# One attention and feed-forward layer: three PSUM banks in turn for the side work of TensorE, and packed weights loaded at another place in the queue

## The chip, the cores and the metric

The kernel runs on one core of a Trainium2 chip. The metric is the device time of one execution in microseconds (us). Most executions of a kernel agree within 0.3%; the three of this one spread by 1%.

## The reference

A layer over x of 1024 tokens by 256: attention with 16 heads, low-rank projections and rotary positions, then a feed-forward part whose three weight matrices (gate, up: 2048 x 256; down: 256 x 2048) come as packed 4-bit codes with one scale for each 32 values. Each part stands between layer norms.

```python
x = x + layernorm(attn(layernorm(x)))
x = x + layernorm(ffn(layernorm(x)))

# attn
c_kv, x_dq = x @ W_dkv, x @ W_dq                 # 1024 x 128 each
k_rope = rope(x @ W_kr)                          # 1024 x 64, shared by the heads
q_nope, q_rope = x_dq @ W_qc[h], rope(x_dq @ W_qr[h])
k_nope, v = c_kv @ W_uk[h], c_kv @ W_uv[h]       # v: 16 columns a head
score = q_nope @ k_nope.T + q_rope @ k_rope.T    # causal
out = softmax(score / sqrt(16)) @ v
return concat(out) @ W_o

# ffn, Wg, Wu, Wd = LUT[codes] * scales
gelu = tanh(0.79788 * (gate + 0.044715 * gate ** 3)) * gate * 0.5 + gate * 0.5
return (gelu * up) @ Wd.T
```

## The kernel before

Every engine has its program written out by hand, with semaphores between them. TensorE (PE) multiplies fp16 pairs: a product of two numbers, each split in a high and a low part, is three matmuls (`split_mm`, L848, L850 and L852).

The attention part is a loop over 192 steps t. Eight groups n of 4 heads by 512 queries have 4 key blocks (even n) or 8 (odd n), and a block takes 4 steps, one a head. In a step PE writes a shift (the row's negative maximum, L991) and the scores of one head into banks 0 to 3; ScalarE (ACT) makes the exponentials (`exps`, L739), and one block later PE multiplies them with the values (`pv`, L1023) into bank 4.

Around these steps PE does side work for groups to come. It is of five kinds, and tables of numbers (`JOB_STEPS` and others) say at which step each piece stands on every engine:

- a job (`qjob`, number j) projects a query or a key part of two heads: kinds K, A, B, S for j mod 4 = 0 to 3, eight jobs for a group. K is taken out of its bank by ACT in two copies (`lift`, L697 and L701, semaphore `s_kn`), the others by VectorE (DVE) in one multiplication (`turn`, L1304, `s_rs`). GpSimd (POOL) then adds and splits the rotated queries (`rotate`, L522, L525, L531), with ACT's copy `query_hi` (L713) in the middle; `key_low` (L510) does it for the keys, and SyncE (SP) places them by DMA.
- a unit of maxima (`maxima`, L956, 152 of them) is a rough score whose row maximum DVE reduces (L1312, `s_mx`), which gives the shifts.
- a shift transposition (`shift_rows`, L973), once a group, taken out by ACT (L747, `s_mte`).
- a weights job (`wjob`, L928, 24 of them) transposes dequantized weights; ACT takes the high part (L726, L730), DVE then the low one (`wlo`, L1391, L1395, `s_wfr`).
- two rope products (L894) for the keys' shared rotary part.

The chunks of packed weights are 12. For each, SP loads codes (`load_codes`), DVE unpacks them in four operations (`spread`, L1373, L1377, L1380, L1382), POOL multiplies by the scales (`dequant`, L549), and two weights jobs follow. Once, between the `key_low` and the `rotate` with m = 5, POOL takes a maximum over the partitions (`partition_all_reduce`, L607) for the scales; it waits for `scale_maxima` on DVE (step 23).

Before the change the units use banks 5 and 6 in turn, and everything else uses bank 7. `aux_free` makes each user of bank 7 wait until the one before it in `AUX` is out:

```python
i = AUX.index(use)
st, m = AUX[i - 1] if i else ("shift", 0)
```

From step 160 (`STEP0`) on, the attention's output is projected in banks 5 and 6 (`tail`). The feed-forward part follows, 32 iterations over 128 neurons by 512 tokens, and holds no side work of these kinds.

## Time and profile before

| | |
|---|---|
| Time, median of 3 runs | 500.54 us (498.6 to 503.61) |
| Time of the profiled execution | 499.66 us |
| its span, first to last instruction | 497.9 us |
| mean granted clock of TensorE | 0.970 |
| busy: PE, DVE, ACT, POOL | 432.2, 316.1, 228.5, 198.5 us |
| attention steps 0 to 191 | about 50 to 355 us |

Starts are counted from the span's start. A row of the timeline gives start, duration, engine, line, operation, output and inputs, and in brackets how long the engine sat idle before it and what ended that. PE's weight loads are rows of their own (PEld) and overlap its matmuls. The row of a stretch gives its bounds, its length, then the busy time of PE, PEld, DVE, ACT and POOL with the number of instructions, the granted clock of TensorE (1.00 is 2.4 GHz, 0.50 is 1.2 GHz), the DMA share and GB/s.

### The profile page before, as it was taken

How to read it: one execution, taken by the hardware profiler on the slowest of the kernel's cores; microseconds unless marked ns; L12 is line 12 of the kernel's file. 1: busy time of each engine (PE TensorE's matmuls, PEld its weight loads, DVE VectorE, ACT ScalarE, POOL GpSimd, SP SyncE). 2: the span in 40 equal slices, each digit the busy share in tenths (PEclk: the TensorE clock that was granted, in tenths of full speed). 3: DMA queues.
4: the chain of work that ended last, by engine and by line, in shares of the span. 5: the costliest groups of instructions: out<-in, count | busy, mean ns of one | idle time of the engine just before them, and what ended most of it. 6: DMA issues, size and time to landing. Idle time of an engine off the chain costs nothing.

```text
span 497.9 us, 7594 instructions
## 1 busy us (share of the span) xinstructions
PE 432.2 (87%) x2810; PEld 221.9 (45%) x2810; DVE 316.1 (63%) x607; ACT 228.5 (46%) x352; POOL 198.5 (40%) x205
## 2 busy tenths in 40 slices
...
GB/s 216 191 120 87 10 85 1 22 21 0 22 23 21 24 21 44 21 22 22 23 21 23 21 43 44 27 17 1 1 0 2 1 1 1 1 11 12 21 1 43
DMA packets 28148, 16.09 MB, mean 32 GB/s; under 512 B 14160, under 2 KB 27216, under 8 KB 28112
## 3 DMA queue, kind: packets, MB, share of 16 engines
...
q8 instruction: 23, 0.38, 0.3%
q14 instruction: 13, 0.11, 0.1%
...
## 4 chain that ended last, share of the span: by engine, by line
PE 68%; DVE 21%; issue 4%; ACT 3%; POOL 2%; DMA 1%; POOLq 0%; SPq 0%; ACTq 0%; DVEq 0%
PE PS L848 16%; PE PS L850 15%; PE PS L852 15%; DVE MXB L1312 7%; PE PS L1023 5%; PE PS L956 4%; PE PS L991 2%; DVE STG L1304 2%; PE PS L928 2%; DVE RAW L1373 2%; DVE BITS L1377 1%; DMA X<-in_L_attn_x_dram 1%; PE PS L1070 1%; DVE RAW L1382 1%; PE PS L962 1%
## 5 line engine op out<-in xcount | busy, mean ns | idle before, releaser
L739 ACT ACTIVATE PT<-PS,nrm 128x1024 f32<-128x1024 f32 (+3 forms) x96 | 86.2, 901 | 94.7 <-PE PS L1010 72.1
L1312 DVE TENSOR_REDUCE MXB<-PS 128x1 f32<-128x512 f32 (+3 forms) x152 | 93.4, 656 | 26.2 <-PE PS L962 21.3
L956 PE MATMUL PS<-KK,QQ 128*128 128x512 f16 (+3 forms) x192 | 54.4, 336 | 25.9 <-DVE MXB L1312 15.8
L618 POOL TENSOR_TENSOR QQ<-PT,QQ 128x512 f16<-128x512 f32 x32 | 37.0, 1157 | 86.0 <-ACT QQ L839 86.0
L848 PE MATMUL PS<-QQ,KK 128*128 128x512 f16 (+3 forms) x192 | 64.1, 334 | 0.0
L850 PE MATMUL PS<-QQ,KK 128*128 128x512 f16 (+3 forms) x192 | 63.7, 332 | 0.0
L852 PE MATMUL PS<-QQ,KK 128*128 128x512 f16 (+3 forms) x192 | 63.5, 331 | 0.0
L825 ACT ACTIVATE PT<-PS,SM 128x512 f32<-128x512 f32 x32 | 22.0, 688 | 58.7 <-PE PS L852 58.7
L531 POOL TENSOR_TENSOR QQ<-STG,QQ 128x512 f16<-128x512 f32 x32 | 37.0, 1180 | 25.0 <-ACT QQ L713 24.9
L549 POOL TENSOR_TENSOR DQ<-RAW,SG 128x1024 f32<-128x1024 f16 x12 | 23.3, 1944 | 52.2 <-DVE RAW L1382 52.2
L1023 PE MATMUL PS<-PT,V 128*17 128x512 f32 (+3 forms) x384 | 41.0, 501 | 0.0
L956 PEld LDWEIGHTS PS<-KK,QQ 128*128 128x128 f16 x192 | 16.9, 98 | 50.6 <-DVE MXB L1312 35.1
L1525 DVE SCALAR_TENSOR_TENSOR PT<-PT,PS 128x512 f32<-128x512 f32 x32 | 22.0, 687 | 25.4 <-ACT PT L832 25.4
L522 POOL TENSOR_TENSOR STG<-STG 64x512 f32<-64x512 f32 x14 | 18.0, 1286 | 48.8 <-DVE STG L1304 41.6
L848 PE MATMUL PS<-WP,QQ 128*128 128x256 f16 x128 | 34.9, 273 | 1.7 <-POOL QQ L618 1.7
L852 PE MATMUL PS<-WP,QQ 128*128 128x256 f16 x128 | 34.9, 273 | 0.0
L850 PE MATMUL PS<-WP,QQ 128*128 128x256 f16 x128 | 34.9, 273 | 0.0
L1304 DVE TENSOR_TENSOR STG<-PS,CA 128x512 f32<-128x512 f32 x16 | 11.0, 689 | 36.5 <-PE PS L852 36.5
L1521 DVE SCALAR_TENSOR_TENSOR PT<-PT,PS 128x512 f32<-128x512 f32 x32 | 22.0, 688 | 18.6 <-ACT PT L825 17.9
L713 ACT ACTIVATE QQ<-STG 128x512 f16<-128x512 f32 x32 | 18.4, 626 | 27.5 <-POOL STG L525 21.2
L510 POOL TENSOR_TENSOR KST<-STG,KST 128x512 f16<-128x512 f32 x16 | 18.9, 1186 | 28.9 <-ACT STG L701 28.9
L1010 PE MATMUL PS<-identb,maskb 128*128 128x128 bf16 x128 | 28.1, 220 | 0.0
(192 smaller groups left out, 906.4 us busy)
## 6 DMA issues: line engine op xcount, KB each, us to landing
...
```

The lines of the kernel that those rows point to most:

```text
L531: i = nc.gpsimd.tensor_tensor(QQ[:, n % 3, 2 * p + e, 1, :], (a, b)[e], QQ[:, n % 3, 2 * p + e, 0, :], ALU.subtract)
L549: nc.gpsimd.tensor_tensor(DQ[:, q % 2, :].rearrange("p (b k) -> p b k", k=QB), codes, sc.unsqueeze(2).broadcast_to([128, 32, QB]), ALU.mul ...
L618: nc.gpsimd.tensor_tensor(IH[:, k % 3, 1, :], itr[:, k % 2, :], IH[:, k % 3, 0, :], ALU.subtract).then_inc(m_lo, 1)
L739: nc.scalar.activation(PT[:, k % 2, 2 * p:2 * p + 2, 0:w], PS[:, 2 * p:2 * p + 2, 0:w], ACT.Exp, scale=ESC).then_inc(s_ex, 1)
L825: nc.scalar.activation(sq[:, k % 2, :], bank(k % 2), ACT.Square, scale=K3[:, n:n + 1]).then_inc(m_sq, 1)
L848: nc.tensor.matmul(out_, lhs[0], rhs[0], start=start, stop=False, skip_group_check=not check)
L850: nc.tensor.matmul(out_, lhs[0], rhs[1], start=False, stop=False, skip_group_check=not check)
L852: return nc.tensor.matmul(out_, lhs[1], rhs[0], start=False, stop=stop, skip_group_check=not check)
L956: mm = nc.tensor.matmul(PS[:, b, w * i:w * i + w], QQ[:, n % 3, h0 + i, 0, 128 * s:128 * s + 128], KK[:, g % 2, h0 + i, 0, k0:k1], start=( ...
L1010: mm = nc.tensor.matmul(PS[:, h, 0:128], maskb[:, :], identb[:, :], start=False, stop=True)
L1023: mm = nc.tensor.matmul(PS[32 * h:32 * h + DH + 1, 4, start(k):512], V[:, b, HG * g + h, :], PT[:, k % 2, h, 0:512 - start(k)], start=(b = ...
L1312: V_.tensor_reduce(MXB[:, n % 2, part, s, h0:h0 + nh], bank(5 + u % 2, nh * (k1 - k0)).rearrange("p (h t) -> p h t", h=nh), AX.X, ALU.max) ...
```

## The change

One list `AUX` now holds all uses of side work in PE's order, the units and the first shift among them. Up to step 160 they take banks 5, 6 and 7 in turn (`AUX_BANK`), and from there bank 7. `aux_free` waits for the use before it in the same bank, three uses back, by the semaphore of its kind; a unit therefore can wait for a job's, a shift's or a weights job's reader. Jobs 8 and 12 of the start go from banks 7 and 3 to 3 and 4, each behind one more `turn`; DVE's clearing of bank 4 waits for the fourth `lift`. The second half of the shared rotary keys goes out in 8 transfers where there were 12 (for the second buffer whole, 4 transfers of both halves). `load_codes` for chunk q + 2 stands in SP's queue behind the step of the second weights job of chunk q, where it stood behind the step of chunk q's `dequant`; its wait (`s_deq`) is the same. All tables of steps are new. POOL's order is the same, instruction by instruction.

```diff
-        ld_kr = [[sem(f"ld_kr{a}{hf}") for hf in range(2)] for a in range(2)]
+        ld_kr = [sem(f"ld_kr{a}") for a in range(3)]
...
-        JOB_STEPS = [0, 0, 0, 0, 0, 0, 0, 0, 0, 0, 3, 3, 0, 4, 5, 7, 13, 17, 19, 20, 23, 25, 27, 28,
+        JOB_STEPS = [0, 0, 0, 0, 0, 0, 0, 0, 0, 1, 1, 2, 0, 2, 2, 3, 7, 9, 15, 16, 19, 21, 22, 27,
...
-        ROPE_STEPS = [0, 0]
+        ROPE_STEPS = [0, 1]
...
-        WJOB_STEPS = [47, 53, 57, 59, 99, 102, 105, 108, 143, 144, 146, 148, 149, 152, 153, 159,
+        WJOB_STEPS = [47, 53, 58, 59, 106, 106, 108, 111, 146, 147, 147, 153, 154, 157, 159, 162,
...
-        AUX = []
+        AUX = [("unit", u) for u in range(UNITS_UPTO[0])] + [("shift", 0)]
         for t in range(4 * NQ):
+            if t == 4 * FIRST[GROUPS - 1]:
+                TURNS = len(AUX)
             AUX += [("rope", i) for i in at(ROPE_STEPS, t)]
             AUX += [("job", j) for j in LATER_JOBS if JOB_STEPS[j] == t]
+            AUX += [("unit", u) for u in at(UNIT_STEPS, t, UNITS_UPTO[0])]
             AUX += [("weights", j) for j in at(WJOB_STEPS, t)]
             AUX += [("shift", n) for n in at(SHIFT_STEPS, t, 1)]
+        AUX_BANK = [5 + i % 3 if i < TURNS else 7 for i in range(len(AUX))]
+
+        def aux_bank(*use):
+            return AUX_BANK[AUX.index(use)]
+
+        def aux_before(use):
+            i = AUX.index(use)
+            was = [c for c in range(i) if AUX_BANK[c] == AUX_BANK[i]]
+            return AUX[was[-1]] if was else None
...
-        FIRST_BANKS = {0: 6, 1: 3, 2: 4, 3: 6, 4: 7, 5: 7, 6: 3, 7: 4, 8: 7, 12: 3}
+        FIRST_BANKS = {0: 6, 1: 3, 2: 4, 3: 6, 4: 7, 5: 7, 6: 3, 7: 4, 8: 3, 12: 4}
...
-                for q in at(DEQUANT_STEPS, t):
-                    if q + 2 < len(CHUNKS):
-                        load_codes(q + 2)
+                for j in at(WJOB_STEPS, t):
+                    if j % 2 and j // 2 + 2 < len(CHUNKS):
+                        load_codes(j // 2 + 2)
...
-                i = AUX.index(use)
-                st, m = AUX[i - 1] if i else ("shift", 0)
+                st, m = aux_before(use)
...
-                if u >= 2:
-                    pe.wait_ge(s_mx, u - 1)
+                if u >= 3:
+                    aux_free(("unit", u))
...
-            pe.wait_ge(s_rs, 4)
+            pe.wait_ge(s_rs, 5)
             pe.wait_ge(s_plo, 4)
             qjob(8)
-            pe.wait_ge(s_rs, 5)
+            pe.wait_ge(s_rs, 6)
             qjob(12)
...
+            dve.wait_ge(s_kn, 4)
             V_.memset(bank(4), 0.0).then_inc(s_ov, 1)
```

PE, steps 2 and 3 (KK and QQ are keys and queries, XD the query latents, WP the projection weights; three rows of XD, WP are one job). Before:

```order
L848 MATMUL PS<-QQ,KK 128x512
L850 MATMUL PS<-QQ,KK 128x512
L852 MATMUL PS<-QQ,KK 128x512
L1010 MATMUL PS<-identb,maskb 128x128
L848 MATMUL PS<-XD,WP 128x512 [waits s_rs]
L850 MATMUL PS<-XD,WP 128x512
L852 MATMUL PS<-XD,WP 128x512
L848 MATMUL PS<-XD,WP 128x512 [waits s_rs]
L850 MATMUL PS<-XD,WP 128x512
L852 MATMUL PS<-XD,WP 128x512
L991 MATMUL PS<-MT,onesb 128x384 [waits s_ex]
L991 MATMUL PS<-MT,onesb 128x384 x3
```

With the change, the same place:

```order
L866 MATMUL PS<-QQ,KK 128x512
L1025 MATMUL PS<-identb,maskb 128x128
L862 MATMUL PS<-XD,WP 128x512 [waits s_rkf]
L864 MATMUL PS<-XD,WP 128x512
L866 MATMUL PS<-XD,WP 128x512
L862 MATMUL PS<-XD,WP 128x512 [waits s_rs]
L864 MATMUL PS<-XD,WP 128x512
L866 MATMUL PS<-XD,WP 128x512
L862 MATMUL PS<-XD,WP 128x512 [waits s_rs]
L864 MATMUL PS<-XD,WP 128x512
L866 MATMUL PS<-XD,WP 128x512
L862 MATMUL PS<-QQ,KK 128x512
```

Jobs 10 and 11 stood behind step 3, each waiting for the `turn` of the job before it. Now 9 and 10 stand behind step 1, and 11, 13 and 14 behind step 2: 11 waits for the reader of the second rope product, whose bank it takes, 13 for the `turn` of 9, and 14 for that of 10.

ACT, around the steps 16 to 24 (PT is `exps`, KST and STG are `lift`(20), QQ is `query_hi`(4), OT the take-out of a finished group). Before:

```order
L739 ACTIVATE PT<-PS,nrm 128x1024 [waits s_pv,s_sc] x2
L770 ACTIVATE OT<-PS 128x512 [waits s_pv]
L739 ACTIVATE PT<-PS,nrm 128x1024 [waits s_pv,s_sc] x2
L697 ACTIVATE KST<-PS 128x512 [waits ld_k0,s_aux]
L701 ACTIVATE STG<-PS 128x512 [waits s_klo]
L713 ACTIVATE QQ<-STG 128x512 [waits s_rot]
L713 ACTIVATE QQ<-STG 128x512
```

With the change (the first row is steps 17 and 19 in both):

```order
L753 ACTIVATE PT<-PS,nrm 128x1024 [waits s_pv,s_sc] x2
L710 ACTIVATE KST<-PS 128x512 [waits ld_k0,s_aux]
L714 ACTIVATE STG<-PS 128x512 [waits s_klo]
L726 ACTIVATE QQ<-STG 128x512 [waits s_rot]
L726 ACTIVATE QQ<-STG 128x512
L784 ACTIVATE OT<-PS 128x512 [waits s_pv]
L753 ACTIVATE PT<-PS,nrm 128x1024 [waits s_pv,s_sc] x4
```

`lift`(20) and `query_hi`(4) moved ahead of the take-out and of the exponentials of steps 21 and 23.

DVE, up to the end of group 7's maxima, around steps 149 to 154 (KK<-PS,KK is `wlo`). Before:

```order
L1391 TENSOR_TENSOR KK<-PS,KK 128x512 [waits s_whl]
L1380 TENSOR_SCALAR RAW<-RAW 128x512
L1382 TENSOR_TENSOR RAW<-BITS,RAW 128x512 [waits s_v]
L1312 TENSOR_REDUCE MXB<-PS 128x1 [waits s_am] x2
L1391 TENSOR_TENSOR KK<-PS,KK 128x512 [waits s_whl]
L1312 TENSOR_REDUCE MXB<-PS 128x1 [waits s_am] x4
L1391 TENSOR_TENSOR KK<-PS,KK 128x512 [waits s_whl]
L1312 TENSOR_REDUCE MXB<-PS 128x2 [waits s_am] x2
L1391 TENSOR_TENSOR KK<-PS,KK 128x512 [waits s_whl]
L1312 TENSOR_REDUCE MXB<-PS 128x4 [waits s_am]
L1321 TENSOR_TENSOR MXB<-MXB 128x16 [waits s_mx]
L1326 TENSOR_SCALAR NM<-MXB 128x16 [waits s_mt,s_v]
```

With the change, up to the same row:

```order
L1406 TENSOR_TENSOR KK<-PS,KK 128x512 [waits s_whl] x2
L1387 SCALAR_TENSOR_TENSOR RAW<-RAW 128x512 [waits ld_raw1]
L1391 TENSOR_SCALAR BITS<-RAW 128x512 [waits s_bits,s_v]
L1394 TENSOR_SCALAR RAW<-RAW 128x512 [waits s_v]
L1396 TENSOR_TENSOR RAW<-BITS,RAW 128x512 [waits s_v]
L1326 TENSOR_REDUCE MXB<-PS 128x1 [waits s_am] x5
L1326 TENSOR_REDUCE MXB<-PS 128x2 [waits s_am] x2
L1406 TENSOR_TENSOR KK<-PS,KK 128x512 [waits s_whl]
L1326 TENSOR_REDUCE MXB<-PS 128x4 [waits s_am]
L1335 TENSOR_TENSOR MXB<-MXB 128x16 [waits s_mx]
L1340 TENSOR_SCALAR NM<-MXB 128x16 [waits s_mt,s_v]
L1341 SCALAR_TENSOR_TENSOR NM<-MXB,NM 128x16 [waits s_v]
```

The last three rows of each piece end the maxima of group 7 and make its shift. Of the eight `wlo` of chunks 4 to 7, seven stand ahead of them in the old order (rows ahead of the piece counted) and four in the new one.

## Rows read from the trace of the kernel before

**Rows 1.** The page's part 1: busy us, share of the span and instructions.
```profile
PE 432.2 (87%) x2810; PEld 221.9 (45%) x2810; DVE 316.1 (63%) x607; ACT 228.5 (46%) x352; POOL 198.5 (40%) x205
```

**Rows 2.** Busy time of the engines in ten stretches.
```profile
50.00:65.00 15.00, 10.40 (x37) 3.62 (x37) 7.10 (x7) 7.68 (x10) 8.53 (x13) 0.90 0.18 42
72.00:92.00 20.00, 15.15 (x113) 6.30 (x105) 17.08 (x31) 4.80 (x9) 6.16 (x6) 1.00 0.06 14
101.00:119.00 18.00, 15.89 (x84) 5.59 (x82) 9.25 (x22) 8.56 (x11) 6.32 (x6) 1.00 0.06 15
119.00:126.00 7.00, 0.00 (x0) 0.00 (x0) 2.78 (x13) 1.15 (x3) 2.51 (x2) 0.81 0.00 0
140.00:159.00 19.00, 17.52 (x141) 8.06 (x139) 17.33 (x30) 8.25 (x12) 7.17 (x6) 1.00 0.11 29
202.00:219.00 17.00, 13.10 (x110) 6.15 (x106) 16.23 (x22) 6.24 (x10) 10.17 (x8) 1.00 0.07 17
219.00:270.00 51.00, 48.69 (x347) 22.08 (x340) 25.65 (x45) 25.95 (x35) 16.22 (x14) 1.00 0.11 26
270.00:303.00 33.00, 24.96 (x198) 12.46 (x196) 30.75 (x46) 13.93 (x22) 16.00 (x11) 1.00 0.11 33
303.00:320.00 17.00, 15.60 (x143) 8.44 (x141) 14.68 (x26) 9.22 (x14) 3.83 (x2) 1.00 0.10 32
355.00:480.00 125.00, 124.88 (x763) 76.15 (x764) 81.15 (x151) 61.34 (x101) 45.74 (x50) 1.00 0.02 5
```

**Rows 3.** What PE's maxima (L956) waited for: us, times.
```profile
  DVE MXB L1312: 50.9, 94
```

**Rows 4.** Timeline of DVE and PE, steps 3 to 7.
```profile
60.97 0.68 DVE L1304 TENSOR_TENSOR STG<-PS,CA 128x512 f32<-128x512 f32 x1
...
61.70 0.46 PE L848 MATMUL PS<-XD,WP 128*128 128x512 f16 x1 [2.08 <-DVE STG L1304]
...
63.80 0.61 PE L848 MATMUL PS<-XD,WP 128*128 128x512 f16 x1 [0.79 <-DVE STG L1304]
...
71.34 0.38 PE L956 MATMUL PS<-KK,QQ 128*128 128x512 f16 x1
```

**Rows 5.** The costliest stretch of reductions, in the chain that ended last: start, us.
```profile
73.66 7.28 DVE MXB L1312 x12
```

**Rows 6.** Timeline of PE, ACT and POOL, steps 17 to 31.
```profile
93.88 0.63 PE L848 MATMUL PS<-QQ,KK 128*128 128x512 f16 x1
...
97.74 1.12 ACT L739 ACTIVATE PT<-PS,nrm 128x1024 f32<-128x1024 f32 x1 [1.22 <-PE PS L852]
...
99.89 0.38 PE L848 MATMUL PS<-XD,WP 128*128 128x512 f16 x1
...
100.54 0.38 PE L848 MATMUL PS<-QQ,KK 128*128 128x512 f16 x1
...
101.51 1.27 POOL L522 TENSOR_TENSOR STG<-STG 64x512 f32<-64x512 f32 x1 [15.21 <-DVE STG L1304]
...
104.65 1.16 ACT L713 ACTIVATE QQ<-STG 128x512 f16<-128x512 f32 x2
...
105.89 2.27 POOL L531 TENSOR_TENSOR QQ<-STG,QQ 128x512 f16<-128x512 f32 x2 [1.76 <-ACT QQ L713]
...
108.11 1.17 POOL L510 TENSOR_TENSOR KST<-STG,KST 128x512 f16<-128x512 f32 x1
...
114.90 0.38 POOL L607 PARTITION_ALL_REDUCE gx<-gx  x1 [5.62 <-issue]
...
122.22 1.25 POOL L522 TENSOR_TENSOR STG<-STG 64x512 f32<-64x512 f32 x1 [6.95 <-issue]
...
126.10 0.48 PE L956 MATMUL PS<-KK,QQ 128*128 128x384 f16 x1 [7.10 <-issue]
```

**Rows 7.** Timeline of DVE, the same operation of a spread twice.
```profile
296.00 0.43 DVE L1377 TENSOR_SCALAR BITS<-RAW 128x512 int32<-128x512 int32 x1
...
298.85 2.02 DVE L1377 TENSOR_SCALAR BITS<-RAW 128x512 int32<-128x512 int32 x1
```

More of the change, by code:

```diff
@@ L724, in whi @@
                     act.wait_ge(s_aux, 8 * GROUPS)
+                src = bank(aux_bank("weights", j))
                 if m < 2:
-                    nc.scalar.activation((WG, WU)[m][0][:, k, 512 * c:512 * c + 512], bank(7),
+                    nc.scalar.activation((WG, WU)[m][0][:, k, 512 * c:512 * c + 512], src,
                                          ACT.Copy).then_inc(s_whl, 1)
@@ L730, in whi @@
                     nc.scalar.activation(WD[0][:, n0:n0 + 4, 128 * h:128 * h + 128],
-                                         bank(7).rearrange("p (n c) -> p n c", n=4), ACT.Copy)\
+                                         src.rearrange("p (n c) -> p n c", n=4), ACT.Copy)\
                         .then_inc(s_whl, 1)
@@ L746, in shift_rows @@
                     act.wait_ge(s_sc, 2 * (LAST[n - 2] + 1))
-                nc.scalar.activation(MT[:, n % 2, :], bank7b[:, 0:512], ACT.Copy)\
+                nc.scalar.activation(MT[:, n % 2, :], bankb(aux_bank("shift", n))[:, 0:512], ACT.Copy)\
                     .then_inc(s_mte, 1)
@@ L887, in aux_free @@
                 else:
-                    pe.wait_ge({"rope": s_rkf, "weights": s_wfr, "shift": s_mte}[st], m + 1)
+                    pe.wait_ge({"rope": s_rkf, "weights": s_wfr, "shift": s_mte, "unit": s_mx}[st],
+                               m + 1)
             def rope(i):
@@ L893, in rope @@
                 for k in range(2):
-                    mm = nc.tensor.matmul(bank(7), (KR2S, KR2)[i][:, k, :], xT[1][:, k, :],
+                    mm = nc.tensor.matmul(bank(aux_bank("rope", i)), (KR2S, KR2)[i][:, k, :],
+                                          xT[1][:, k, :],
                                           start=(k == 0), stop=(k == 1))
@@ L1312, in maxima @@
                 V_.tensor_reduce(MXB[:, n % 2, part, s, h0:h0 + nh],
-                                 bank(5 + u % 2, nh * (k1 - k0)).rearrange("p (h t) -> p h t", h=nh),
+                                 bank(aux_bank("unit", u), nh * (k1 - k0)).rearrange("p (h t) -> p h t", h=nh),
                                  AX.X, ALU.max).then_inc(s_mx, 1)
@@ L1387, in wlo @@
                 dve.wait_ge(s_whl, j + 1)
+                src = bank(aux_bank("weights", j))
                 if m < 2:
```

59 lines of the change are left out of this document (29 added, 30 removed), and 14 rows, old and new, of the table UNIT_STEPS.

## The prediction

> **What bounds the kernel now.** The page's first two parts come first: PE is busy 87% of the span and DVE 63% [rows 1], and the granted clock is full in eight of ten stretches [rows 2]. So the time is PE's work plus the time in which PE waits, and the stretches say where that is [rows 2]. From 355 to 480 us, the feed-forward part, PE is busy 124.88 of 125 us; nothing can be won there, and the change leaves it alone. In the attention part the idle time of PE (length less PE's busy time) is 4.60 us from 50 to 65, 4.85 from 72 to 92, 2.11 from 101 to 119, the whole 7.00 from 119 to 126, 1.48 from 140 to 159, 3.90 from 202 to 219, 2.31 from 219 to 270, 8.04 from 270 to 303 and 1.40 from 303 to 320: 35.7 us, all before step 160, where the change acts.
>
> What ends the waits is of three sorts. The maxima waited for DVE's reductions 94 times, 50.9 us by their own measure [rows 3]; that sum counts the weight load's wait and the matmul's twice, so it is a sign and no term. Early jobs wait for the `turn` of the job before them in bank 7: 2.08 and 0.79 us idle at step 3 [rows 4]. And at step 31 PE stands still for 7.10 us with nothing shown as releaser [rows 6]. Reading the other engines there gives it: the unit needs `query_hi`(5) on ACT, which needs the two additions of `rotate`(5) on POOL (from 122.22), and POOL has sat 6.95 us behind the maximum over partitions (114.90, 0.38 us), before which it sat 5.62 us too [rows 6]. From the end of `key_low`(5), 108.11 + 1.17 = 109.28 us, to the start of `rotate`(5) POOL is gone for 12.94 us, which I read as a fixed cost of going into that instruction and back: 5.62 + 0.38 + 6.95 = 12.95.
>
> **Front, up to step 16.** With three banks, jobs 9 to 15 no longer run one by one. But `turn`(9) starts at 60.97 us in any case [rows 4]: DVE is behind the two rope products, which move by nothing or some tenths (ROPE_STEPS 0, 0 to 0, 1). By then PE has done jobs 9, 10 and 11 and stands before 13. So a wait of some 2.9 us (2.08 + 0.79) stays, now in one piece, and what follows it decides: the matmul at 63.80 took 0.61 us where the one at 99.89 took 0.38 [rows 4, 6], and the stretch's clock was 0.90 [rows 2]. If PE falls to 1.2 GHz again, the six jobs are done near the same time and the first unit of group 1 (71.34 us [rows 4]) is at most 0.3 us earlier. If it stays at 2.4 GHz, jobs and scores of steps 2 to 7 take about half of it less, some 2.6 us. I take the slow end, 0.3, because the wait ahead is as long.
>
> Then come 27 units of group 1, bound by DVE: 12 reductions in a row took 7.28 us, 0.61 each [rows 5], so 27 cost 16.4, and DVE's busy time in the 20 us from 72 to 92 is 17.08 [rows 2]. Of the 2.92 us of DVE idle there I leave 1.0 to the shift's transposition and copy at the end, which stay (an estimate); some 1.9 are gaps that a third bank closes. Against that stand the `turn` of job 17, moved into the run (step 9; 0.68 us as in [rows 4]), and a unit behind `lift`(16), whose two copies on ACT can hold back the fourth use, some 0.5. Net 0.7. **Step 16 starts 1.0 us earlier** in the slow case, 3.3 in the fast; I take 1.5.
>
> **Steps 16 to 32.** What counts here is not PE but when POOL gets through. Job 19 goes from step 20 to 16, job 20 from 23 to 19, `query_hi`(4) from 24 to 19, and POOL's order is unchanged. Before, from job 19's first matmul (99.89) over `rotate`(4) (101.51), `query_hi`(4) (104.65), POOL's low parts (105.89) and `key_low`(5) took until 109.28 [rows 6]. Now job 19 follows step 16, where step 17 stood, at 93.88. ACT sets the next link: `exps` of step 19 (97.74, 1.12 us), `lift`(20) (two copies, taken like the two of `query_hi`, 1.16), `query_hi`(4) (1.16), then POOL's 2.27 and 1.17: 97.74 + 1.12 + 1.16 + 1.16 + 2.27 + 1.17 = 104.6 us. That is 4.7 earlier than 109.28, and 6.2 with the 1.5 above. DVE's `scale_maxima`, which the maximum over partitions waits for, is now behind two more `turn`s (1.4 us); POOL's 5.62 us of going in cover it, and without that cover 1.4 of the 4.7 would be lost. `rotate`(5), `query_hi`(5) and the waiting unit follow at fixed distances: the unit starts at 126.10 - 6.2 = 119.9. PE's waits for single jobs between 101 and 119 (2.11 us [rows 2]) go, and job 28 is now done ahead of the stall (0.65, from job 19's first matmul at 99.89 to the next row at 100.54), so the idle time of 7.10 becomes 7.10 - 4.7 + 2.11 - 0.65 = 3.9. **Gain up to step 32: 6.2 + 0.65 = 6.9 us**, the largest term.
>
> **Behind the stall.** From 140 to 159 DVE is busy 17.33 of 19 us [rows 2]: where DVE is full, a third bank lets PE run one unit further ahead and no faster. Of 1.48 idle I take back 0.7. From 202 to 219 DVE is busy 16.23 of 17: one `turn` (job 45) leaves the stretch (0.68) and DVE's 0.77 of gaps close: 1.5 of 3.90. From 219 to 270: 0.5 of 2.31 (jobs at 111 to 115 no longer one by one). From 270 to 311, up to group 7's shift, three `wlo` and two `turn`s leave (5 x 0.69 = 3.4; a `wlo` reads the same 128 x 512 of PSUM as a `turn`, an estimate), and DVE's gaps are 2.25 in the first 33 us [rows 2]: at most 5.7 of PE's 9.4 idle. Some gaps are DVE waiting for its own chain or for POOL, so 4.0. The three weights jobs go behind it at the same cost, 0.65 each, to where PE is busy anyway; PE's work is the same, so only idle time counts. Sum: 0.7 + 1.5 + 0.5 + 4.0 = **6.7 us**.
>
> **What costs nothing, and its cover.** The loads: only chunk 5's codes change place against a key transfer, and they are wanted at step 139, 28 steps later. Those from chunk 6 on stand in the same order. Chunks 6 to 9 wait for `dequant`s that wait for the moved weights jobs, 3 to 5 steps later than before; the tightest is chunk 9, whose load starts near step 155 for `spread`(9) at 161, some 2 us to spare by the steps; if that goes, DVE waits while PE has scores to do. The 4 fewer transfers for the rotary rows aren't waited for now. One more `turn` ahead of jobs 8 and 12 is 0.7 us at a place where DVE's units wait for keys: 0 to 0.5, inside the 1.5 taken. Starts of POOL's work shift against DVE's: the same DVE operation took 0.43 us and, under a `dequant`, 2.02 [rows 7]. The Trainium skill (SBUF — State Buffer, "SBUF: two separate sides") has VectorE and GpSimd share a port pair as an exclusive lock held for a whole instruction; this trace agrees with 0.43 against 2.02. By that rule each of the eight later spreads is worth 1.6 us either way, which would move the sum by some us in both directions and gives it no sign.
>
> **The sum.** 499.66 (the profiled execution's time; span 497.9) - 6.9 - 6.7 = 486.1 us. That execution is 0.9 below the median of 500.54, so the median of the changed kernel should be **487 us**.
>
> **The rivals.** *A, the third bank brings nothing later.* DVE is busy 30.75 of 33 us from 270 to 303, and a queue in front of a full engine doesn't shorten it; then only the gain up to step 32 is left, and 1 of the 6.7: 500.5 - 6.9 - 1 = 492.6. Against it: five of DVE's operations leave that stretch. The Trainium skill tells of a kernel in which "Adding PSUM double-buffering gave no further gain" (TensorE: Matmul & The Clock Gate, "HAM oscillation"), which is this case. The trace agrees where DVE is full (30.75 of 33 us) and not at step 3 (2.08 us idle for one bank).
>
> *B, POOL's detour doesn't come earlier.* If `query_hi`(4) or `lift`(20) waits for POOL or for keys at its new place, the fixed 12.94 us start where they did; the stall stays, and left are 0.65 and the later 6.7: 493.2. For it: ACT's order is now `lift`, `query_hi` before the exponentials. Against: `rotate`(4) needs only job 19, which leads by 4 steps.
>
> *C, slower: ACT holds the shared banks.* A unit now waits for the reader of the use three back, and 12 of those are `lift`s, each of two copies behind an exponential of 1.12 us on ACT. A unit that used to wait only for DVE can wait 1.1 + 1.1 = 2.2 us, and DVE is starved meanwhile. It decides from the point where ACT's release is later than three uses on PE, that is where side work stands densely (steps 27 to 36, 73 to 86, 124 to 135). Nine such waits are 19.8 us: 500.5 - 13.6 + 19.8 = 506.7. For it: the stretches are those with most jobs. Against: ACT is busy 13.93 of 33 us from 270 on and 25.95 of 51 from 219 on [rows 2], so it mostly waits itself, and between a K job and the third use behind it stand one to three heads of scores (0.65 us each).
>
> *D, the fast clock at the start* gives the 1.8 us more of the front; with the later terms at their upper ends (1.48, 3, 1 and 5.7, 11.2 in all, where more than DVE's gaps would have to close in the second) it is 500.5 - 8.7 - 11.2 = 480.6.
>
> **How the numbers follow.** Forecast (484 to 490, where the terms of 1.5 and 4.0 are off by some 3 together) 0.52, D and what lies below 484 0.12, A 0.14, B 0.10, C 0.09, no change at all 0.03. The range goes from 480.5, just under D, to where A and B have their upper ends, 496. A measurement of this kernel tells no change from one of about 1%, 5 us. Faster by over 1%, below 495.5: 0.80; within: 0.12; slower: 0.08.
>
> **What would show it.** PE's idle time at step 31 (before the unit that started at 126.10) near 3.9 us, with that unit's start near 120, and POOL's `key_low`(5) ending near 103: the main term. DVE without gaps between 72 and 90: the front. PE's idle from step 133 to 157 at about 5 us, not 9. Wrong would be: idle before units with ACT's `lift` as releaser (C), a stall of 7 us or more (B), PE idle unchanged behind step 80 (A).

## The result, and the profile after

The changed kernel took 476.44 us (median of 4, 474.78 to 477.7) against 499.57 us for the kernel before in the same job: a ratio of 0.9557, 95% interval 0.9518 to 0.9596. The forecast of 487 us had the direction and was 10.6 us too high; the time lies 4 us under the range, which ended at 480.5. The profiled execution took 476.89 us with a span of 475.1.

The page's part 1 after, which answers to [rows 1]:

```profile
PE 426.1 (90%) x2810; PEld 222.1 (47%) x2810; DVE 307.1 (65%) x607; ACT 227.7 (48%) x352; POOL 197.4 (42%) x205
```

The instructions are the same in number. Of 22.8 us of span PE's idle time gave 16.7 (span less busy: 65.7, now 49.0), and PE's own busy time 6.1, though it does the same work: it ran less of it at a low clock (mean granted clock 0.978, before 0.970). DVE, also with the same work, is busy 9.0 us less.

Stretches cut at the same steps in both kernels, at the shift matmuls of the step, before (from 30 us to step 0, then steps 0 to 16, 16 to 32, 84 to 112, 132 to 160; columns as in [rows 2]):

```profile
30.00:50.37 20.37, 14.03 (x63) 7.46 (x64) 15.19 (x26) 7.28 (x14) 10.64 (x9) 0.83 0.45 104
50.37:92.63 42.26, 32.72 (x185) 12.91 (x181) 26.72 (x41) 15.19 (x23) 19.28 (x22) 0.92 0.14 32
92.63:129.00 36.37, 26.95 (x139) 9.13 (x136) 14.23 (x36) 13.44 (x17) 11.75 (x11) 0.88 0.04 8
202.90:239.60 36.70, 31.30 (x274) 16.29 (x271) 30.35 (x46) 15.32 (x23) 11.18 (x8) 1.00 0.09 23
271.50:315.10 43.60, 35.03 (x297) 18.70 (x293) 40.08 (x64) 18.46 (x29) 17.08 (x12) 1.00 0.10 31
```

The same five, after:

```profile
30.00:47.99 17.99, 12.40 (x63) 6.82 (x64) 14.95 (x26) 7.36 (x15) 10.73 (x9) 0.91 0.38 89
47.99:87.40 39.41, 32.15 (x191) 13.42 (x188) 26.85 (x43) 14.96 (x23) 19.15 (x22) 0.96 0.21 47
87.40:118.00 30.60, 24.00 (x136) 8.67 (x132) 12.01 (x34) 14.40 (x19) 11.70 (x11) 0.92 0.04 10
191.50:223.70 32.20, 31.11 (x276) 16.72 (x272) 25.64 (x44) 15.43 (x25) 8.91 (x6) 1.00 0.06 15
256.20:291.80 35.60, 32.91 (x279) 17.25 (x275) 33.41 (x58) 16.92 (x26) 16.04 (x12) 0.95 0.13 38
```

They are 2.4, 2.9, 5.8, 4.5 and 8.0 us shorter, 23.5 together; of the others steps 32 to 84 gave 0.4 us, and steps 112 to 132 and 160 to 191 took 0.6 and 0.8 us more. In the last two stretches shown DVE's busy time fell by 4.7 and 6.7 us, most of what the stretch did.

Part of such a difference belongs to the clock and not to the code. The kernel with the third `spread` later is the kernel before up to step 84, and the one with weights jobs 8 to 15 old is the changed kernel there. In their profiled executions the clock was full in steps 0 to 16:

```profile
49.84:89.81 39.97, 30.12 (x185) 12.26 (x181) 26.71 (x41) 15.07 (x23) 19.20 (x22) 1.00 0.18 41
48.05:85.93 37.88, 30.45 (x191) 12.94 (x187) 26.69 (x43) 15.07 (x23) 19.15 (x22) 1.00 0.23 52
```

PE's idle time is nearly the same as above (9.9 against 9.5 us before, 7.4 against 7.3 after), so of the 2.9 us some 2.1 are the change, and the rest is what each of the two profiled executions lost to 1.2 GHz, 2.3 and 1.5 us.

PE in steps 2 to 7, after (the answer to [rows 4]):

```profile
58.45 0.61 PE L862 MATMUL PS<-XD,WP 128*128 128x512 f16 x1 [2.69 <-DVE STG L1318]
...
61.41 0.61 PE L864 MATMUL PS<-QQ,KK 128*128 128x512 f16 x1
...
61.84 0.40 PE L866 MATMUL PS<-QQ,KK 128*128 128x512 f16 x1
...
67.15 0.59 PE L972 MATMUL PS<-KK,QQ 128*128 128x512 f16 x2 [0.39 <-ACT QQ L726]
```

The wait is in one piece, 2.69 us, as foreseen. Behind it matmuls of 128x512 took about 0.61 us, with the clock at 1.2 GHz, but only to 61.8; before, they took 0.63 to near 68.6. The first unit of group 1 starts 4.2 us earlier (71.34 before).

POOL around the maximum over partitions, and PE behind it, after (the answer to [rows 6]):

```profile
96.24 1.17 POOL L523 TENSOR_TENSOR KST<-STG,KST 128x512 f16<-128x512 f32 x1
103.17 0.38 POOL L620 PARTITION_ALL_REDUCE gx<-gx  x1 [5.76 <-issue]
111.28 1.25 POOL L535 TENSOR_TENSOR STG<-STG 64x512 f32<-64x512 f32 x1 [7.72 <-issue]
...
115.14 0.48 PE L972 MATMUL PS<-KK,QQ 128*128 128x384 f16 x1 [6.16 <-issue]
```

`key_low`(5) ends at 97.41 where the forecast had 103, the detour (POOL's way into that instruction and out again) takes 13.87 us (12.94 before), and the unit starts at 115.1, not 120.

DVE's unpacking of chunk 2 (steps 84 to 112), before:

```profile
209.01 1.37 DVE L1373 SCALAR_TENSOR_TENSOR RAW<-RAW 128x512 int32<-128x512 int32 x1
210.42 1.37 DVE L1377 TENSOR_SCALAR BITS<-RAW 128x512 int32<-128x512 int32 x1
...
213.03 1.17 DVE L1380 TENSOR_SCALAR RAW<-RAW 128x512 int32<-128x512 int32 x1
214.24 1.53 DVE L1382 TENSOR_TENSOR RAW<-BITS,RAW 128x512 int32<-128x512 int32 x1
```

POOL over the same time, before:

```profile
209.91 1.60 POOL L525 TENSOR_TENSOR STG<-STG 64x512 f32<-64x512 f32 x1
212.76 2.45 POOL L531 TENSOR_TENSOR QQ<-STG,QQ 128x512 f16<-128x512 f32 x2 [1.26 <-ACT QQ L713]
```

A `spread` after (chunk 3 of the same stage), with no POOL beside it:

```profile
208.90 0.68 DVE L1387 SCALAR_TENSOR_TENSOR RAW<-RAW 128x512 int32<-128x512 int32 x1
209.61 0.43 DVE L1391 TENSOR_SCALAR BITS<-RAW 128x512 int32<-128x512 int32 x1
...
211.01 0.42 DVE L1394 TENSOR_SCALAR RAW<-RAW 128x512 int32<-128x512 int32 x1
211.47 0.69 DVE L1396 TENSOR_TENSOR RAW<-BITS,RAW 128x512 int32<-128x512 int32 x1
```

The same four operations take 5.44 us beside POOL's and 2.22 alone, and POOL's own half of `rotate` 1.60 where its twin takes 1.26. Chunk 2's own `spread` still meets POOL after the change, in two of its four operations, and takes 3.5 us. I call what DVE's operations take above their shortest durations the excess: in steps 84 to 112 it fell from 4.1 to 1.3 us, in steps 132 to 160 from 5.6 to 2.8.

### The profile page after: what moved, and what is told of

It reads as the page before. It is cut to its first block, busy times and chain, and to the rows that moved or that the text cites. A ratio compares the mean times of both kernels' runs of the same rounds, so it can differ in the third digit from the quotient of the medians.

```text
span 475.1 us, 7577 instructions
## 1 busy us (share of the span) xinstructions
PE 426.1 (90%) x2810; PEld 222.1 (47%) x2810; DVE 307.1 (65%) x607; ACT 227.7 (48%) x352; POOL 197.4 (42%) x205
## 4 chain that ended last, share of the span: by engine, by line
PE 68%; DVE 20%; ACT 4%; issue 4%; POOL 2%; DMA 1%; POOLq 0%; SPq 0%; DVEq 0%; ACTq 0%
PE PS L862 16%; PE PS L864 15%; PE PS L866 15%; DVE MXB L1326 8%; PE PS L1038 6%; PE PS L972 4%; PE PS L1006 3%; ACT PT L753 2%; PE PS L943 2%; DVE RAW L1387 2%; DMA X<-in_L_attn_x_dram 1%; PE PS L1085 1%; DVE BITS L1391 1%; DVE STG L1318 1%; PE PS L891 1%
## 5 line engine op out<-in xcount | busy, mean ns | idle before, releaser
L1326 DVE TENSOR_REDUCE MXB<-PS 128x1 f32<-128x512 f32 (+3 forms) x152 | 91.4, 655 | 20.9 <-PE PS L978 11.5
L972 PE MATMUL PS<-KK,QQ 128*128 128x512 f16 (+3 forms) x192 | 53.1, 337 | 15.3 <-issue 6.2
L862 PE MATMUL PS<-QQ,KK 128*128 128x512 f16 (+3 forms) x192 | 63.7, 332 | 0.0
L862 PE MATMUL PS<-WP,QQ 128*128 128x256 f16 x128 | 34.9, 273 | 1.7 <-POOL QQ L631 1.6
L866 PE MATMUL PS<-WP,QQ 128*128 128x256 f16 x128 | 34.9, 273 | 0.0
L864 PE MATMUL PS<-WP,QQ 128*128 128x256 f16 x128 | 34.9, 273 | 0.0
L972 PEld LDWEIGHTS PS<-KK,QQ 128*128 128x128 f16 x192 | 16.8, 99 | 36.4 <-DVE MXB L1326 19.1
L862 PEld LDWEIGHTS PS<-QQ,KK 128*128 128x128 f16 x192 | 18.8, 98 | 17.5 <-issue 8.0
```

Source lines behind the costliest of these rows:

```text
L862: nc.tensor.matmul(out_, lhs[0], rhs[0], start=start, stop=False, skip_group_check=not check)
L864: nc.tensor.matmul(out_, lhs[0], rhs[1], start=False, stop=False, skip_group_check=not check)
L866: return nc.tensor.matmul(out_, lhs[1], rhs[0], start=False, stop=stop, skip_group_check=not check)
L972: mm = nc.tensor.matmul(PS[:, b, w * i:w * i + w], QQ[:, n % 3, h0 + i, 0, 128 * s:128 * s + 128], KK[:, g % 2, h0 + i, 0, k0:k1], start=( ...
L1326: V_.tensor_reduce(MXB[:, n % 2, part, s, h0:h0 + nh], bank(aux_bank("unit", u), nh * (k1 - k0)).rearrange("p (h t) -> p h t", h=nh), AX.X ...
```

## The experiments

Times are medians; a ratio is to the kernel before, in the same job. "Old" and "new" are the numbers in the tables of before and of the change.

| kernel | us | ratio, 95% interval |
|---|---|---|
| banks only | 495.24 | 0.9966, 0.9936 to 0.9997 |
| tables only | 516.69 | 1.0397, 1.0346 to 1.0447 |
| new tables below step 64 | 488.56 | 0.9823, 0.9778 to 0.9869 |
| new tables from step 64 | 482.84 | 0.9714, 0.9669 to 0.976 |
| detour early, on the change | 468.40 | 0.9387, 0.9348 to 0.9426 |
| the same, repeated | 470.02 | 0.9426, 0.9397 to 0.9455 |
| detour early, on before | 493.01 | 0.9888, 0.9846 to 0.993 |
| weights jobs 8 to 15 old | 477.50 | 0.9565, 0.9534 to 0.9596 |
| loads old | 476.03 | 0.9537, 0.9497 to 0.9576 |
| before, third `spread` 5 steps later | 497.62 | 1.0003, 0.9967 to 1.0038 |
| late units old | 478.97 | 0.9594, 0.956 to 0.9629 |
| middle jobs old | 480.80 | 0.9634, 0.9599 to 0.967 |
| middle units old | 476.25 | 0.9546, 0.9512 to 0.958 |
| late jobs and dequants old | 475.69 | 0.9536, 0.9503 to 0.9569 |
| middle jobs old, third `spread` later | 475.68 | 0.9541, 0.9507 to 0.9575 |
| late units and weights jobs old | 481.94 | 0.9687, 0.9631 to 0.9743 |
| late units and jobs old | 478.26 | 0.9639, 0.9565 to 0.9714 |
| late jobs and weights jobs old | 477.75 | 0.9602, 0.9547 to 0.9656 |

**Banks or tables, front or back.** Four kernels split the change: all old tables on the new banks; all new tables on the old banks; and on the new banks either half of the tables.

```diff
 # banks only: the changed kernel with every table old
-        JOB_STEPS = [0, 0, 0, 0, 0, 0, 0, 0, 0, 1, 1, 2, 0, 2, 2, 3, 7, 9, 15, 16, 19, 21, ...
+        JOB_STEPS = [0, 0, 0, 0, 0, 0, 0, 0, 0, 0, 3, 3, 0, 4, 5, 7, 13, 17, 19, 20, 23, 25, ...
 # tables only: the kernel before with every table new
```

> The changed kernel with all eight step tables of the kernel before: three banks in turn, loads at the new place, nothing moved by a table. Theory 1 (the gain is mostly the order of the steps: POOL's detour starts earlier, and DVE's operations no longer meet POOL's): 491 to 494 us, that is the group 0 units before step 0 (2.4 us), the gaps between reductions in steps 8 to 15 (some 2), and 2 to 4 elsewhere. Theory 2 (the third bank itself brings it): 480 us or less. Theory 3, nothing without the tables: 497 to 500.

> The kernel before with all eight new step tables and its old banks (units in 5 and 6, the rest in 7). Theory 1 (order): 482 to 487 us, since key_low(5) still ends some 7 us earlier than before and the stretch of steps 132 to 160 keeps at least 6 of its 8 us. Theory 2 (banks): 493 or more, because jobs placed one behind the other (steps 1, 2, 115) wait in the single bank 7.

> The changed kernel with the new steps where they lie below 64 and the old ones from 64 on. If the gains of the stages add up, it keeps the 11.1 us of steps 0 to 63 and loses what the tables bring later: 484 to 488 us, with the third bank's own share of the later stages left in it. If the later gain is the third bank's, it stays at 476 to 479.

> The changed kernel with the old steps where they lie below 64 and the new ones from 64 on. By the sum of stages: 499.6 less 11.3 of steps 64 to 191 less the 2 to 4 that banks alone bring in front: 484 to 487 us; key_low(5) ends within 3 us of 109 and the stall at step 31 is about 7 us again. If front and later gains are one thing, 479 or less.

The third bank alone is worth 0.3% (495.24, 1.2 us above the expected 491 to 494), the new order alone costs 4% (516.69; expected were 482 to 487 if the order was what counts, and 493 or more if the banks were), and the two together gain 4.4%: neither part holds the gain. What PE waited for from 50 to 355 us, with the tables only (us in total, times, longest):

```profile
PE PS L848 <- DVE STG L1304: 12.1, 11, 4.2
PE PS L928 <- DVE KK L1391: 4.4, 5, 1.5
```

Before, the same for PE L848, and after for its L862:

```profile
PE PS L848 <- DVE STG L1304: 5.5, 5, 2.1
```

```profile
PE PS L862 <- DVE STG L1318: 2.7, 1, 2.7
```

The new order puts jobs side by side, and in one bank each waits for the `turn` of the one before. These waits are 16.5 us with the tables only and 3.5 with the change, of 39.5 us between the two spans; the rest is not taken apart. One stage is different: in steps 16 to 32 the tables alone bring the whole gain, as the banks alone bring almost none (35.8 us against 36.4). With the tables only:

```profile
95.42:125.60 30.18, 24.71 (x137) 8.38 (x133) 13.67 (x34) 14.39 (x19) 11.79 (x11) 0.95 0.04 10
```

Before step 0 it is mostly the banks: step 0 starts at 47.99 us with banks only and at 49.54 with tables only (50.37 before, where 6.8 us ahead of it ran at 1.2 GHz; 3.4 in the other two). The share of the banks is therefore about 1.5 us, and the rest of the 2.4 the clock. On the new banks the halves add up: against the changed kernel, old late tables cost 2.7% of the old time (488.56), old front tables 1.6% (482.84), and all tables old 4.1% (banks only).

**The stall at step 31.** The maximum over partitions moves from behind `key_low`(5) to behind `key_low`(4), ahead of `rotate`(4), where POOL had idle time:

```diff
-        SCALE_STEPS = [23, 30]
+        SCALE_STEPS = [5, 30]
```

> The changed kernel with scale_maxima at step 5 on DVE and so the maximum over partitions at step 7 on POOL, right behind key_low(4), where POOL sat idle for 13.07 us before rotate(4). If the stall at step 31 (6.16 us of PE idle, and slow clock behind it) is POOL's detour of 13.9 us and nothing else, the detour now fills that gap and the time falls to 467 to 471 us, with no idle of over 1.5 us at step 31. If the wait has another cause, the time stays at 476.

> The kernel of e6 once more, timed in five rounds: 467.5 to 469.5 us, ratio 0.935 to 0.943 to the kernel before, if the 468.40 of three rounds holds.

> The kernel before with the same move of scale_maxima to step 5. Its POOL sat idle for 15.21 us before rotate(4). If the detour made the stall of 7.10 us there, 490 to 493 us; if the stall has another cause, 497 to 500. key_low(4) stands at step 13 there, so the detour comes ahead of it: should it hold up key_low(4), and through it rotate(4), 494 to 496.

POOL on the change with this edit:

```profile
74.58 1.16 POOL L523 TENSOR_TENSOR KST<-STG,KST 128x512 f16<-128x512 f32 x1
81.67 0.38 POOL L620 PARTITION_ALL_REDUCE gx<-gx  x1 [5.93 <-issue]
88.88 1.26 POOL L535 TENSOR_TENSOR STG<-STG 64x512 f32<-64x512 f32 x1 [6.82 <-DVE STG L1318]
```

Its steps 16 to 32:

```profile
86.54:109.64 23.10, 22.66 (x137) 8.76 (x133) 8.33 (x15) 14.17 (x19) 10.23 (x9) 1.00 0.06 13
```

The detour still takes 13.1 us (5.93 + 0.38 + 6.82), but ends 2.3 us into step 16, just when DVE hands over the input of `rotate`(4), its recorded releaser. The stall is gone, PE is idle 0.44 us in these steps, and its clock is full (0.92 with the stall). That is 7.5 us of this stretch and 6.4 to 8.0 us of the time: the fastest kernel of the study, 468.4 and 470.0 us in two jobs (the second lies 0.5 us above what was expected of it). On the kernel before it is worth 1.1%, 5.6 us: its steps 16 to 32 fell from 36.4 to 26.2 us, but steps 0 to 16 took 45.0 us instead of 42.3. `key_low`(4) stands behind the detour there, as expected, and starts at 93.55 instead of 85.15; but it serves group 2, and what came late were group 1's units. The place of `scale_maxima` on DVE did that: its twelve operations run from 69.46 to 73.56, ahead of the last `turn` and of the run of reductions, and PE waits for the first of these:

```profile
72.97 0.18 DVE L1342 TENSOR_SCALAR SM<-SM 128x32 f32<-128x32 f32 x1
73.48 0.68 DVE L1304 TENSOR_TENSOR STG<-PS,SS 128x512 f32<-128x512 f32 x1
74.82 1.21 PE L956 MATMUL PS<-KK,QQ 128*128 128x512 f16 x2 [2.14 <-DVE MXB L1312]
```

The first reduction starts 24.6 us after step 0 instead of 21.8, which is the whole of the 2.7. On the changed kernel the same operations end 0.24 us before the first reduction is wanted.

**The loads.** The new place of `load_codes` taken back:

```diff
-                for j in at(WJOB_STEPS, t):
-                    if j % 2 and j // 2 + 2 < len(CHUNKS):
-                        load_codes(j // 2 + 2)
+                for q in at(DEQUANT_STEPS, t):
+                    if q + 2 < len(CHUNKS):
+                        load_codes(q + 2)
```

> The changed kernel with the loads of packed codes behind the dequant steps again. The prediction held the new place to be worth nothing: 476 to 477 us. With the new DEQUANT_STEPS (132 to 135 for chunks 4 to 11) loads of later chunks stand ahead of nothing but finished key transfers; if the order in SP's queue did matter, a key transfer for group 7 waits behind a load and the time is 478 or more.

Its time is 0.4 us from the changed kernel's, with every stage the same to 0.4 us: the new place is worth nothing, as the prediction had it.

**Steps 64 to 111.** Units and jobs taken back one at a time, and then the jobs with one `spread` moved out of POOL's way; last, the same `spread` moved in the kernel before:

```diff
 # middle jobs old (and QHI_STEPS)
-  64, 64, 66, 67, 71, 73, 74, 74, 75, 76, 77, 77, 79, 80, 84, 86,
+  64, 66, 67, 69, 71, 72, 73, 75, 76, 78, 79, 80, 82, 83, 85, 87,
 # with it, or in the kernel before
-        SPREAD_STEPS = [40, 51, 87, 98, ...
+        SPREAD_STEPS = [40, 51, 92, 98, ...
```

> The changed kernel with units, shifts and spreads of steps 64 to 111 at their old steps (they differ by one step, and shift 4 stands at 92 again and not at 86). If the late shift 4 and the units' place are the cause of the 4.4 us in stage 84 to 112: 478.5 to 480.5 us. Otherwise 476 to 477.

> The changed kernel with the jobs and query_hi of steps 64 to 111 at their old steps. Stage 84 to 112 gained 4.4 us. If job 45 and 46, which leave it or come earlier, and the earlier rotations on POOL are the cause, it loses 2 to 4 of them: 478.5 to 480.5 us, with DVE's excess over its shortest durations near 4 us there again. Otherwise 476 to 477.

> The kernel with the mid jobs back (480.80 us) and, besides, the unpacking of chunk 2 at step 92 and not at 87, away from POOL's rotation of keys' partner queries. If its loss of 4.4 us is that meeting, the wait behind it and the slow clock that follows: 476 to 478.5 us, DVE's excess in the stage from 3.2 to under 1.5 us, clock of the stage near 1.00. If the loss is the jobs' place as such: 480 to 481.5, as before the move.

> The kernel before with the unpacking of chunk 2 on DVE at step 92 and not at 87, where two of its operations took 1.37, 1.37, 1.17 and 1.53 us with POOL at work. If meetings of DVE with POOL set that stage (steps 84 to 112, 36.6 us, 4.1 of them over the shortest durations), the stage gets 1.5 to 3 us shorter: 496.5 to 498. If the excess is covered by other waits, no change within 0.3%.

The units are worth nothing in time (476.25), though their stage was 1.4 us longer in that execution: steps 132 to 160 ran at full clock in it and were 1.0 us shorter. The middle weights jobs and dequants were not taken back by themselves. The old jobs cost 4.4 us, and the whole of it is one meeting. DVE and PE with the middle jobs old:

```profile
200.75 1.18 DVE L1392 TENSOR_SCALAR RAW<-RAW 128x512 int32<-128x512 int32 x1
201.96 1.53 DVE L1394 TENSOR_TENSOR RAW<-BITS,RAW 128x512 int32<-128x512 int32 x1
...
204.15 0.39 PE L970 MATMUL PS<-KK,QQ 128*128 128x512 f16 x1 [1.54 <-DVE MXB L1324]
204.74 0.61 PE L970 MATMUL PS<-KK,QQ 128*128 128x512 f16 x1 [0.20 <-DVE MXB L1324]
...
210.84 0.63 PE L970 MATMUL PS<-KK,QQ 128*128 128x512 f16 x1
```

Steps 84 to 112 of that kernel, and below of the one with the `spread` moved as well:

```profile
190.97:228.54 37.57, 34.20 (x277) 17.41 (x273) 28.63 (x44) 15.45 (x25) 10.11 (x7) 0.91 0.06 15
```

```profile
190.42:223.03 32.61, 30.77 (x277) 16.60 (x273) 25.49 (x44) 15.45 (x25) 9.59 (x7) 1.00 0.07 17
```

The old jobs put `rotate` beside chunk 2's `spread`; DVE's four operations take 5.5 us, the reduction behind them is late, PE idles, and from 204.7 to 211.5 the clock is at 1.2 GHz (matmuls of 0.63 us). With the `spread` 5 steps later the excess falls from 3.2 to 0.2 us, the clock is 1.00, the stage 5.0 us shorter (a part of that is the clock) and the time back at 475.68. In the kernel before the same edit took the same meeting away (excess 4.1 to 1.1) and gained nothing that can be told: there PE had kept its full clock in this stage [rows 2], so only 1.0 us of stage was won, and steps 132 to 160, whose code it doesn't touch, took 45.3 us at clock 0.92 in that execution instead of 43.6 at 1.00.

**Steps 112 to 160.** Units (with shifts and one `spread`), jobs (with copies of queries and dequants) and weights jobs, each alone old and in pairs:

```diff
 # late units old
-   126, 126, 127, 127, 128, 128, 129, 130, 130, ... 150, 151, 152, 152, 152, 153, 153, 154]
+   126, 126, 127, 128, 129, 129, 130, 130, 131, ... 149, 151, 151, 152, 152, 153, 153, 154]
-        SPREAD_STEPS = [40, 51, 87, 98, 133, ...
+        SPREAD_STEPS = [40, 51, 87, 98, 135, ...
 # late jobs and dequants old
-   111, 115, 115, 115, 116, 119, 121, 123, 123, 124, 125, 127, 128, 129, 129, 131]
+   112, 113, 114, 115, 116, 119, 121, 123, 124, 126, 127, 130, 131, 132, 133, 134]
-        DEQUANT_STEPS = [39, 44, 93, 106, 132, 133, 134, 134, 134, 135, 135, 135]
+        DEQUANT_STEPS = [39, 44, 93, 106, 137, 138, 139, 140, 144, 146, 147, 152]
 # weights jobs old
-   146, 147, 147, 153, 154, 157, 159, 162,
+   143, 144, 146, 148, 149, 152, 153, 159,
```

> The changed kernel with the eight weights jobs of chunks 4 to 7 at their old steps (143 to 159). It puts three wlo of DVE (2.1 us) ahead of group 7's shift again. If DVE's load ahead of that shift is what counts, stage 132 to 160 gets 2 to 4 us longer: 478.5 to 480.5 us. If the gain there is only the third bank and fewer meetings of DVE with POOL, 476 to 477.

> The changed kernel with the steps of units, shifts and spreads from 112 on as before; jobs, weights jobs and banks as changed. Of the 8.0 us that the stage of steps 132 to 160 gave, this loses most if it is the place of the units (many of them ahead of the weights jobs, shift 6 two steps earlier): 480 to 484 us. If it is the place of the jobs: 477 to 479.

> The changed kernel with jobs, query_hi and dequants from step 112 on at their old steps (the dequants must go with them, for POOL's order). If the jobs' earlier place is the rest of the gain of steps 132 to 160: 480 to 483 us, with PE's idle time there 3 us over the changed kernel's 2.3. If the third bank and the units' place were all of it: 476 to 478.

> The changed kernel with two of its late tables back on their old numbers from step 112 on: units, shifts and spreads, and the weights jobs. Jobs, copies of queries and dequants stay new. All late tables old together cost about 8 us in steps 112 to 160 (68.4 + 8 against 68.0 us by stages), while units alone cost about 2.2, weights jobs alone 0.5 to 1 and jobs alone nothing. Theory P (the old weights jobs stand ahead of the old units, each with a DVE subtraction, and the two together make the wait): about 484, steps 132 to 160 near 45 us. Theory Q (simple sum of the two): 479.5, steps 132 to 160 near 40 us. Theory R (each single effect is noise of meetings between DVE and POOL): between 476 and 484, with DVE's excess over its shortest durations in steps 132 to 160 setting it: 0.8 to 1 us of stage for 1 us of excess over 2.8.

> The changed kernel with units, shifts, spreads, jobs, copies of queries and dequants old from step 112 on; only the weights jobs stay new. This is all late tables old but the weights jobs. Theory P (old weights jobs are needed for the loss): 479, steps 132 to 160 near 39 us. Theory S (old jobs push the old units and the old spreads behind them; weights jobs have no part): 484, steps 132 to 160 near 45 us. Theory R: as far as DVE's excess in steps 132 to 160 goes from 2.8 towards 5.5.

> The changed kernel with jobs, copies of queries, dequants and weights jobs old from step 112 on; units, shifts and spreads stay new. Theory P (units and weights jobs together make the loss): 477, steps 132 to 160 near 38 us. Theory T (old dequants behind old weights jobs put POOL's work beside DVE's spreads, whatever the units): 484, steps 132 to 160 near 44 us with DVE's excess there at 5 us or more. Theory R: by the excess, as for the others.

Steps 132 to 160 by stretch: weights jobs old,

```profile
254.30:292.93 38.63, 33.79 (x284) 17.71 (x280) 35.87 (x60) 17.56 (x27) 16.12 (x12) 0.96 0.12 35
```

late units old,

```profile
255.20:294.16 38.96, 33.03 (x285) 17.86 (x281) 35.15 (x60) 16.45 (x26) 16.31 (x12) 0.96 0.12 35
```

jobs old,

```profile
252.79:289.83 37.04, 33.83 (x288) 17.83 (x285) 34.92 (x60) 17.60 (x28) 16.00 (x12) 1.00 0.13 37
```

units and weights jobs old,

```profile
255.06:297.57 42.51, 35.46 (x288) 18.98 (x285) 37.14 (x62) 17.35 (x27) 16.51 (x11) 0.92 0.11 32
```

units and jobs old,

```profile
251.81:292.81 41.00, 34.13 (x294) 18.23 (x290) 37.88 (x62) 17.34 (x28) 16.48 (x12) 1.00 0.12 33
```

jobs and weights jobs old,

```profile
253.12:293.15 40.03, 34.57 (x292) 18.24 (x288) 37.33 (x62) 18.28 (x29) 16.04 (x12) 1.00 0.12 34
```

and all three, with the middle tables (the kernel with new tables below step 64):

```profile
257.81:303.63 45.82, 38.06 (x297) 19.89 (x293) 40.09 (x64) 18.22 (x29) 16.68 (x11) 0.93 0.10 30
```

DVE's busy time (the third of the five) goes with the length: it is 33.4 us with the change, 34.9 to 35.9 with one table old, 37.1 to 37.9 with two and 40.1 with all, and the stretch is 2.1 to 3.8 us longer than DVE is busy. The two outliers, 5.4 and 5.7 us longer, are those with clocks of 0.92 and 0.93. That clock isn't fixed by the code: the kernel before ran this stretch in 43.60 us at 1.00, the one with its `spread` moved ran the same code in 45.3 at 0.92, and the two runs of the fastest kernel took 34.7 at 1.00 and 35.6 at 0.95. In these traces each fall to 1.2 GHz between steps 112 and 160 lasted 3.4 us, and in both pairs one fall costs about 0.9 us.

The jobs' table also moves work between steps 112 to 132 and this stretch, so the cost of a table is read from steps 112 to 160 as a whole, here less 0.9 us for each fall to 1.2 GHz (an estimate):

| old from step 112 on | steps 112 to 160, us | falls | less the falls | over the change |
|---|---|---|---|---|
| nothing (the change) | 68.1 | 1 | 67.2 | |
| jobs | 68.4 | 0 | 68.4 | 1.2 |
| units | 70.9 | 1 | 70.0 | 2.8 |
| weights jobs | 71.1 | 1 | 70.2 | 3.0 |
| jobs, weights jobs | 71.4 | 0 | 71.4 | 4.2 |
| units, jobs | 71.9 | 0 | 71.9 | 4.7 |
| units, weights jobs | 74.4 | 2 | 72.6 | 5.4 |
| all three, and the middle tables | 76.7 | 2 | 74.9 | 7.7 |

The pairs and the three together are within 0.8 us of the sums of the single tables (4.2, 4.0, 5.8, 7.0), so no pair holds the loss. Each table takes operations of DVE out of the stretch where DVE is full, to steps where it has room.

The times of the whole kernel show less of this, because they hold the clock of other stretches too: in these profiled executions steps 0 to 16, the same code, took between 37.9 and 39.4 us. Taken back alone, weights jobs, units and jobs gave 477.50, 478.97 and 475.69 us. For units with weights jobs the expectation had 479.5 from a simple sum and 484 from a joint wait; 481.94 lies between and decides nothing, and only the stages at a like clock speak for the sum. The other two pairs, 478.26 and 477.75, fit sums. Three theories fell outright: that old jobs push the units (484 expected), that old dequants behind old weights jobs make the meetings (484 expected), and that the excess alone sets the stage: with units and weights jobs old it rose by 1.5 us and the stage by 6.9. What isn't settled is when the low clock comes in this stage, worth 0.9 to 1.8 us in a single execution.

## Why the prediction was wrong

By the steps at which it summed, forecast and measured in the two profiled executions:

| part | forecast | measured |
|---|---|---|
| before step 0 | 0 | 2.4 |
| steps 0 to 16 | 1.5 | 2.9 |
| 16 to 32 | 5.4 | 5.8 |
| 32 to 84 | 0.7 | 0.4 |
| 84 to 112 | 1.5 | 4.5 |
| 112 to 160 | 4.5 | 7.4 |
| 160 to the end | 0 | -0.5 |

**What was right.** The largest term stood: the detour starts earlier by what job 19, `lift`(20) and `query_hi`(4) gain. Counted from step 16, `key_low`(5) ends 6.6 us sooner, 0.9 goes again to a longer detour (13.87 us is the longest of 20 traces, the same code took 12.5 in another), and 5.8 are left against 5.4 forecast. That the stall went with the early detour, in both kernels, shows that this chain held PE at step 31. The size of the idle time was misread: 6.16 us, not 3.9. I had moved PE's arrival at the wait by 3.0 us (1.5 + 2.11 - 0.65) and the unit's start by 6.2. They moved by 10.0 (108.98 against 119.00, each the unit's start less its wait) and 11.0. That error moves no time, since POOL's chain sets the unit's start. The loads at nothing held, and C fell: from 50 to 355 us no matmul of PE waited for a `lift` of ACT, and a weight load did once, for 0.3 us.

**The front, 1.5 against 5.3.** The first step that failed is the term that isn't there: the sum has nothing for the time ahead of step 0, although group 0's units use the banks too. The kernels on the new banks, with old or new tables, started step 0 at about 48 us (47.99, 48.75 and 48.42 in three of them), and the stretch before it shows PE busy 1.6 us less at clock 0.91 instead of 0.83. About 1.5 of the 2.4 us are the banks', as said above, and the rest is clock. The second step is "If PE falls to 1.2 GHz again, the six jobs are done near the same time". It did fall; but the low clock lasted 3.4 us, not 6.8, and `turn`(9) came 3.3 us sooner (57.72), of which the front's start explains 2.4. First unit of group 1: 4.2 us earlier, not 0.3. Whether the clock falls there isn't settled by the code: of 14 traces of kernels with this front, all with this wait of 2.7 us, eight show 3.4 us at 1.2 GHz that begin within 1.5 us of its end, and six none. The 1.1 us gained behind it, in the run of units, is near the 0.7 forecast. Steps 0 to 16 by themselves are 2.1 us shorter at a like clock.

**Steps 84 to 112, 1.5 against 4.5.** The sum counted one `turn` and DVE's gaps. The step that failed is the term put at nothing: it had the right mechanism in hand, [rows 7] and the rule of an exclusive lock, and gave it "no sign". The sign could have been read from the tables: jobs 44, 45 and 47 go from steps 82, 83 and 87 to 79, 80 and 86, and `rotate`(11) on POOL with job 47, while the `spread` it met stays at 87. DVE's excess fell by 2.8 us there. On the new banks two kernels show that this one meeting, and the low clock that follows the idle time it makes, are the whole of what the middle jobs' steps gain. From the kernel before the 4.5 us do not come from the meeting alone: without it that kernel's stage is 1.0 us shorter, the third bank by itself gives 0.2 to 0.3 (at clock 0.95), and how the rest divides between the operations that left DVE and the order is open. The Trainium skill (SBUF — State Buffer, "SBUF: two separate sides") describes how certain instructions of DVE and those of POOL shut each other out for a whole instruction; this case agrees, with 5.44 against 2.22 us for DVE's four operations and 1.60 against 1.26 for POOL's one.

**Steps 112 to 160, 4.5 against 7.4.** The term for five of DVE's operations that leave, 3.4, was right in kind: six leave steps 132 to 160. Mis-sized was what they bring: DVE's busy time fell by 6.7 us, 3.9 by the operations and 2.8 by less excess, for which the sum had nothing, and the 4.0 taken for the stage became 8.0. At a like clock it is 8.9 (43.60 us before and 34.7 in the fastest kernel, both at 1.00), so the 8.0, and the 7.4 of the table, are on the low side. Nor was it the three `wlo` alone: by the table above weights jobs are worth 3.0 us, units 2.8 and jobs 1.2.

**Rival A** was right about the bank and wrong about the change: on its own the third bank left steps 84 to 112 at 36.4 us and 132 to 160 at 45.6 (36.7 and 43.6 before; the 45.6 at clock 0.93, the 43.6 at 1.00). The sentence of the Trainium skill on double buffering (TensorE: Matmul & The Clock Gate, "HAM oscillation") fits that kernel, 0.9966, and not the changed one, whose order took 516.69 us without the third bank.
